# GpSimd gathers the first three items during the first stage, with their indices made ahead of the neighbour flags

**Trace summary.** How to read it: one execution, slowest core, us unless ns; L and a number is a source line. 1 busy time by engine, 2 the same in 40 slices (tenths; PEclk the granted TensorE clock), 3 DMA queues, 4 the chain that set the end, 5 groups by cost and what they waited for, 6 DMA issues and landing times. The chain is left out here.

```text
span 5162.2 us, 72321 instructions
## 1 busy us (share of the span) xinstructions
PE 3180.8 (62%) x15758; PEld 2424.3 (47%) x15758; DVE 3401.2 (66%) x11834; ACT 2870.2 (56%) x7165; POOL 3661.0 (71%) x3635
## 2 busy tenths in 40 slices
PE   3545555536662566256477746766888787777773
PEld 3545555534441444155466644444555465555552
DVE  6587555558887777467499973333677766566664
ACT  0105666638883888358357762333455566666663
POOL 5777777767775777468677717776777677777777
PEclk9555555559986988689689878888556599898987
DMA  2326777868882777446478858887677632222222
GB/s 72 78 71 207 238 240 238 241 129 250 251 250 63 223 228 224 128 149 202 137 200 223 220 158 249 224 226 206 192 210 208 182 77 73 71 73 70 71 73 60
DMA packets 821519, 862.51 MB, mean 167 GB/s; under 512 B 161544, under 2 KB 595309, under 8 KB 820667
## 3 DMA queue, kind: packets, MB, share of 16 engines
q1 hardware_dynamic: 705096, 673.45, 42.5%
q0 software_dynamic: 112896, 179.36, 15.6%
q10 hardware_dynamic: 3314, 7.36, 0.4%
HBM read 494.56 MB, written 370.75 MB: 168 GB/s over the span
## 5 line engine op out<-in xcount | busy, mean ns | idle before, releaser
L1929 POOL DMA_INDIRECT gs_xs<-t_t,kept_idx_b x392 | 369.8, 943 | 229.2 <-issue 118.9
L1035 POOL DMA_INDIRECT t_alpha<-gsm_raw,gsm_edge_idx x392 | 386.2, 985 | 165.8 <-issue 117.7
L2193 POOL DMA_INDIRECT mss_xs<-t_x,kept_idx_a x392 | 388.1, 990 | 144.8 <-issue 117.9
L2185 POOL DMA_INDIRECT out_dram<-mss_o,kept_scat_idx x392 | 395.5, 1009 | 119.4 <-issue 118.5
L534 POOL DMA_INDIRECT sort_xd<-in_x_dram,kept_dst_idx x392 | 380.1, 970 | 140.3 <-issue 118.5
L2049 POOL DMA_INDIRECT gs_xs<-t_z,kept_idx_a x392 | 379.2, 967 | 139.2 <-issue 119.2
L1598 POOL DMA_INDIRECT att_xs<-t_t,kept_idx_a x392 | 371.8, 948 | 134.2 <-issue 116.4
L1025 POOL DMA_INDIRECT gsm_raw<-t_al,kept_idx_b x392 | 378.8, 966 | 124.2 <-issue 118.9
L1227 PE MATMUL gsm_hp<-kept_w,gsm_zT 128*128 128x128 f32 x1568 | 257.8, 314 | 337.1 <-ACT gsm_zT L1093 337.1
L536 POOL DMA_INDIRECT sort_xs<-in_x_dram,kept_src_idx x392 | 379.4, 968 | 119.5 <-issue 118.6
L216 PE MATMUL gs_tp<-kept_ident,gs_xs 128*128 128x128 f32 x784 | 268.2, 361 | 267.8 <-DMA gs_xs<-t_t,kept_idx_b 146.1
(11 more groups left out here) (556 smaller groups left out, 11061.9 us busy)
## 6 DMA issues: line engine op xcount, KB each, us to landing
t_t<-sort_o SPq DMA_DIRECT2D x66, 792.0 KB
t_x<-gsm_o SPq DMA_DIRECT2D x196, 264.0 KB
sort_x<-in_x_dram SPq DMA_DIRECT2D x66, 768.0 KB
gsm_x<-t_t SPq DMA_DIRECT2D x196, 256.0 KB
t_z<-gsm_z SPq DMA_DIRECT2D x196, 256.0 KB
out_dram<-gsm_o SPq DMA_DIRECT2D x196, 256.0 KB, 3.1
t_t<-l_o SPq DMA_DIRECT2D x49, 528.0 KB, 3.1
att_own<-t_t SPq DMA_DIRECT2D x98, 264.0 KB
```

The source lines that it names most:

```text
L1035: pool.indirect_dma_start(T["alpha"], bass.IndirectOffsetOnAxis(edge_idx[:, c:c + 1], 0), raw[:, c, :], None).then_inc(scattered[u], 16)
L1929: pool.indirect_dma_start(xs[u][:, j, :], None, T["t12"], bass.IndirectOffsetOnAxis(K["idx_b"][:, c:c + 1], 0)).then_inc(gathered[u], 16)
L2185: pool.indirect_dma_start(T["out"], bass.IndirectOffsetOnAxis(K["scat_idx"][:, c:c + 1], 0), o[q % BUFS][:, j, :], None, bounds_check=N - ...
L2193: pool.indirect_dma_start(xs[q % BUFS][:, j, :], None, T["x3"], bass.IndirectOffsetOnAxis(K["idx_a"][:, c:c + 1], 0)).then_inc(gathered[q ...
```

**Timings so far.**

| what | value |
|---|---|
| time, median of 3 runs | 5165.31 us (5158.11 to 5167.69) |
| profiled execution, its own time | 5164.06 us |
| profiled execution, its span | 5162.2 us |
| GpSimd (POOL) busy | 3661.0 us, 71% |
| VectorE (DVE) busy | 3401.2 us, 66% |
| TensorE (PE) busy | 3180.8 us, 62% |
| ScalarE (ACT) busy | 2870.2 us, 56% |

**Reference program.**

```python
h = (x @ W).reshape(N, H, C)
row, col = (edge_index[0], edge_index[1])      # src, dst
s_src = jnp.einsum('nhc,hc->nh', h, a_src)
s_dst = jnp.einsum('nhc,hc->nh', h, a_dst)
alpha = jax.nn.leaky_relu(s_src[row] + s_dst[col], negative_slope=0.2)
seg_max = jax.ops.segment_max(alpha, row, num_segments=N)
...
x = _layernorm(x + _L0_gnn_ref(x, edge_index, ...), axis=-1)
```

**Patch.** GpSimd gathers items 0, 1 and 2 (24 indirect DMAs) at the end of its part of `prepare`, behind a new semaphore `idx_set`. The row tiles `xd` and `xs` and the semaphores `gathered` are made before the first stage and freed after the second. VectorE casts the source indices second, and takes the turned `srow` and `cur` and clips them to integers before it works out the neighbour flags; the three clearings of the index tiles, which are then overwritten whole, are gone. TensorE turns `srow` and `cur` first and `scat` third. The second stage's GpSimd loop starts at item 3.

```diff
@@ prepare
+            pool.wait_ge(idx_set, 1)
+            for q in range(EARLY_ITEMS):
+                gather_item(pool, A, K, early, q)
...
             link(dve.tensor_copy(cur[:], ints[:, 0, :].rearrange("p (b i) -> p b i", b=4)))
+            link(dve.tensor_copy(srow[:], ints[:, 2, :].rearrange("p (b i) -> p b i", b=4)))
+            dve.sem_inc(chunkify, 1)
             link(dve.tensor_copy(nxt[:], ints[:, 1, :].rearrange("p (b i) -> p b i", b=4)))
-            link(dve.tensor_copy(srow[:], ints[:, 2, :].rearrange("p (b i) -> p b i", b=4)))
             link(dve.memset(scat[:], 0.0))
             link(dve.memset(final[:], 0.0))
+            take(0, 2)
+            dve.wait_ge(pe_used, 2)
+            dve.tensor_scalar(K["src_idx"][:, 0:CHUNKS], srcB[:], float(N - 1), None, ALU.min)
+            dve.tensor_scalar(K["dst_idx"][:, 0:CHUNKS], K["dstB"][:], float(N - 1), None, ALU.min).then_inc(idx_set, 1)
             link(dve.tensor_tensor(same[0:rows], cur[0:rows], nxt[0:rows], ALU.is_equal))
...
-            take(0, 4)
-            for tile in (K["scat_idx"], K["src_idx"], K["dst_idx"]):
-                link(dve.memset(tile[:], 0))
+            take(2, 4)
             dve.wait_ge(pe_used, 4)
             dve.tensor_copy(K["scat_idx"][:, 0:CHUNKS], scatB[:])
-            dve.tensor_scalar(K["src_idx"][:, 0:CHUNKS], srcB[:], float(N - 1), None, ALU.min)
-            dve.tensor_scalar(K["dst_idx"][:, 0:CHUNKS], K["dstB"][:], float(N - 1), None, ALU.min)
...
-            for src in [scat, srow, cur, final, rhatR[:, 0], rhatR[:, 1], rhatR[:, 2]]:
+            for src in [srow, cur, scat, final, rhatR[:, 0], rhatR[:, 1], rhatR[:, 2]]:
                 if n > 1:
                     pe.wait_ge(pe_used, n - 1)
+                if n == 2:
+                    pe.wait_ge(chunkify, 2)
                 if n == 4:
-                    pe.wait_ge(chunkify, 2)
+                    pe.wait_ge(chunkify, 3)
...
+EARLY_ITEMS = 3
+def gather_item(pool, A, K, early, q):
+    u = q % BUFS
+    for j in range(4):
+        c = 4 * q + j
+        pool.indirect_dma_start(early["xd"][u][:, j, :], None, A["x"],
+                                bass.IndirectOffsetOnAxis(K["dst_idx"][:, c:c + 1], 0)).then_inc(early["gathered"][u], 16)
+        pool.indirect_dma_start(early["xs"][u][:, j, :], None, A["x"],
+                                bass.IndirectOffsetOnAxis(K["src_idx"][:, c:c + 1], 0)).then_inc(early["gathered"][u], 16)
@@ scores_and_sort
-            for q in range(ITEMS):
+            for q in range(EARLY_ITEMS, ITEMS):
                 t, u = q // BUFS, q % BUFS
                 wait_item(pool, xd_stored, t, u, 4, 16)
                 wait_item(pool, turned, t, u, 4)
-                for j in range(4):
-                    c = 4 * q + j
...
+                gather_item(pool, A, K, early, q)
```

More of the change, by code:

```diff
@@ L217, in accumulate_turned, with prepare @@
     return pe.matmul(out, lhsT=b, rhs=ident[:], start=False, stop=True, is_transpose=True)
-def prepare(nc, A, T, K):
+def prepare(nc, A, T, K, early):
     with ExitStack() as ctx:
@@ L268, in prepare @@
         norm_ready = sem("norm_ready")
-        chunkify = sem("chunkify")
+        chunkify, idx_set = sem("chunkify"), sem("idx_set")
         same_ready, cont_stored = sem("same_ready"), sem("cont_stored")
@@ L363, in _, with take @@
             link = chain_of(dve, chain_v)
+            blocks = [(srow, srcB[:]), (cur, K["dstB"][:]), (scat, scatB[:]), (final, K["lastB"][:])] + \
+                     [(rhatR[:, c], K["rhatB"][:, c, :]) for c in range(3)]
+            def take(first, last):
+                for n in range(first, last):
+                    dve.wait_ge(pe_done, n + 1)
+                    dve.tensor_copy(blocks[n][1].rearrange("p (r b) -> p b r", b=4), pt[n % 2][:, :, 0:rows]).then_inc(pe_used, 1)
             link(dve.memset(ints[:], PAD_ID))
@@ L390, in _ @@
             dve.sem_inc(chunkify, 1)
[L391 to L397, removed]
             dve.wait_ge(vec_loaded, 48)
@@ L455, in _ @@
                 n += 1
-            pe.wait_ge(chunkify, 3)
+            pe.wait_ge(chunkify, 4)
             pe.wait_ge(w_loaded, 16 * 12)
@@ L465, in prepare, with early_rows, scores_and_sort @@
     end_stage(nc, owned)
-def scores_and_sort(nc, A, T, K):
+EARLY_ITEMS = 3
+def early_rows(nc, ctx):
+    sb, ps, sem, sems, owned = stage_makers(nc, ctx, "early")
+    return {"xd": [sb(f"xd{u}", [P, 4, D]) for u in range(BUFS)], "xs": [sb(f"xs{u}", [P, 4, D]) for u in range(BUFS)],
+            "gathered": sems("gathered"), "owned": owned}
+def gather_item(pool, A, K, early, q):
[6 more added lines that the diff above has]
+                                bass.IndirectOffsetOnAxis(K["src_idx"][:, c:c + 1], 0)).then_inc(early["gathered"][u], 16)
+def scores_and_sort(nc, A, T, K, early):
     with ExitStack() as ctx:
         sb, ps, sem, sems, owned = stage_makers(nc, ctx, "sort")
-        xd = [sb(f"xd{u}", [P, 4, D]) for u in range(BUFS)]
-        xs = [sb(f"xs{u}", [P, 4, D]) for u in range(BUFS)]
+        xd, xs, gathered = early["xd"], early["xs"], early["gathered"]
+        owned.extend(early["owned"])
         xdT = [sb(f"xdT{v}", [P, 4, P]) for v in range(2)]
@@ L513, in scores_and_sort @@
         flip = ps("flip", [P, 2, SORTF])
-        gathered, xd_stored, turned, copied = sems("gathered"), sems("xd_stored"), sems("turned"), sems("copied")
+        xd_stored, turned, copied = sems("xd_stored"), sems("turned"), sems("copied")
         scored, al_ready, al_stored = sems("scored"), sems("al_ready"), sems("al_stored")
@@ L2441, in build @@
         K = kept(sb)
-        totals = ExitStack()
+        totals, rows = ExitStack(), ExitStack()
+        early = early_rows(nc, rows)
         for stage in STAGES[:stop]:
@@ L2450, in build @@
                 K["cont"] = sb("cont", [P, EP], mybir.dt.uint8)
-            stage(nc, A, T, K)
+            if stage is prepare or stage is scores_and_sort:
+                stage(nc, A, T, K, early)
+            else:
+                stage(nc, A, T, K)
+            if stage is scores_and_sort:
+                rows.close()
             if stage is first_layer:
```

**Outcome.** Run time stayed within half a per cent, down by 0.21%.

| what | before | after |
|---|---|---|
| time, median of 16 runs each | 5166.2 us | 5154.55 us |
| lowest to highest | 5158.11 to 5170.58 us | 5149.79 to 5159.42 us |
| ratio, with its 95% interval | | 0.9979 (0.9971 to 0.9986) |
| profiled execution, its span | 5162.2 us | 5147.6 us |

The kernel became 11.65 us faster. The predicted gain was 26 us, so more than half of it is missing.

What follows compares the result with a forecast made beforehand. The prediction took GpSimd to bound the kernel after the first stage: 24 gathers moved forward give 30 us, the first stage ends about 4 us later, net 26 us. Sum 5165.3 - 26 = 5139 us; predicted 5140 us, from 5128 to 5157.

Steps and rivals of the forecast that it cites:

- GpSimd's issue of gathers bounds the second stage.: Second stage: 392 + 392 gathers at about 1.25 us of issue each; moving 24 forward gives 30 us.
- The indices are ready at about 16.3 us.: First stage: source cast second, two turns, copies and clips bring the indices to about 16.3 us instead of 26.3 us.
- The first stage ends about 4 us later, and item 3 starts near 49 us.: Stage border: early gathers run to 46.3 us or near 47.3 us; item 3 started near 75 us before; net 26 us.
- The wait for TensorE's turns does not grow.: Second stage: the sort moves forward with the items, so GpSimd's 21.8 us wait for TensorE stays near 22 us.
- the prediction's rival: Second stage: sort's chain stays, holding TensorE until its old time plus 4 us; about 5169 us; slower had chance 0.04.
- "After that nothing but issue holds GpSimd, and the lead reaches the stage's end.": Second stage: beyond the wait for TensorE only gather issue holds GpSimd, so the 26 us lead lasts; nothing later changes.

**Why the prediction was right in its direction and wrong in its size.**

The main cause of the measured outcome: GpSimd's issue of gathers, 1.25 us each, sets the length of the second stage, so gathers moved into the idle first stage give time back; but only 11.65 us of the 26 us forecast arrived, because the first gather of item 4 then waited 11.65 us for the store of item 0. That store was issued at 64.5 us, behind two edge-list loads of 97 partitions, and took 9.8 us to land. With the three stores put ahead of those loads and nothing else changed, the kernel took 5139.87 us against 5160.9 us for the kernel before in that series, a gain of 21.0 us; with the loads cut into 96 and 1 partitions it took 5139.15 us, a gain of 21.75 us. The two edits remove the wait in different ways and give nearly the same time. The other 3.5 us of the forecast gain were lost earlier, at the end of the first stage.

Point by point:

- **GpSimd's issue of gathers bounds the second stage.** Right. The lead at item 4 (11.6 us), at the stage's last gather (11.8 us) and in the whole time (11.65 us) is the same.
- **The indices are ready at about 16.3 us.** Right: the second clip ended at 15.9 us and the first gather started at 16.20 us.
- **The first stage ends about 4 us later, and item 3 starts near 49 us.** The size was off by 4 us: item 3 started at 53.2 us. The 24 gathers took 32.8 us where the prediction had 30 to 31, as some of the first were stretched, one to 2.31 us. From GpSimd's last gather to the next stage it took 3.5 us, where VectorE's last operation had been followed by the next stage within 1.2 us. So the lead was 22.5 us and not 26 us from the start. The prediction counted all three items as gained; with two items gathered early item 3 started at 53.16 us, so the third brought nothing.
- **The wait for TensorE's turns does not grow.** Right: 21.7 us after 21.8 us. Nor did the sort hold the lead back; that was the prediction's rival, by which VectorE's sort does not move forward, TensorE is held and the kernel takes about 5169 us. Its first turn became bound by VectorE (TensorE waited 3.3 us), the next ones followed the items again, and VectorE's total wait for turns fell from 60.4 to 40.5 us. Even with the sort starting 10 us later than before, with the stores put ahead of the loads, the gain was 21.0 us.
- **"After that nothing but issue holds GpSimd, and the lead reaches the stage's end."** This is the step that failed. GpSimd waits for two things before it refills a buffer, the turn of the item four back and the store of it. Only the first was priced; the second had no row among the waits before. The store had 19 us to spare there: issued at 59.2 us, landed 7.8 us later, its buffer wanted at 86 us. The change moved the want to 63.2 us and the start of the loads' issue 8 us later, to 53.7 us, and the store landed at 74.3 us. Most of the delay was readable in the trace before: the issue of the fourth load held the sync engine for 9.11 us.

The size of the early part decides how much of this is paid. With two items gathered early instead of three, GpSimd's last gather ended at 38.6 us and VectorE's last operation at 40.9 us, the next stage began at 42.4 us, and the wait for the store was 2.90 us. That kernel took 5143.22 us against 5160.9 us, a gain of 17.7 us. The cut of the loads alone, without early gathers, was worth nothing (5161.18 us against 5160.9 us): its worth was seen only together with the change.

What stays open: why the border behind GpSimd's last gather took 3.5 us was not tried. The data of that gather moved for the most part between 49.5 and 50.0 us, and nothing moved from 50.5 us on, so this movement covers at most 1.5 us of it. The stores put first and only two items gathered early were not tried together.

**What to carry to other kernels.**

When work of one engine is moved earlier, list every wait of that engine in the code and compute for each when it will be wanted and when it will be met, also for those with no row in the trace, as their slack was only hidden. Check what else is first in the queue that meets them: a one-time load that was harmless can stand exactly in front. Move no more than fits into the idle time of the receiving stage, since a barrier passes any overrun on to all engines: here the third item gained GpSimd nothing and started the others' second stage 10 us later.

**What the runs showed of the hardware.**

- **Loads of 97 partitions moved at the share of one DMA engine of 16.** While they were nearly alone the DMA share was 0.07 at 25 GB/s. Two such loads and two small ones kept the lists from VectorE until 73.9 us, and the sync engine was held 9.23 us at an issue. As 96 + 1 partitions the lists were there at 57.4 us and no issue of a load took over 0.32 us.
- **A store in the same queue lands late behind such loads.** The first of the 256 KB stores of items 0 to 2 took 9.8 us behind the loads; ahead of them the three took 2.5 us (median).
- **Some gathers were slower beside VectorE operations with two inputs.** GpSimd was busy 2.31 us with one gather while VectorE squared the 128x1536 vectors, and 1.25 and 1.43 us with two beside three multiplications of 128x512, against 0.94 us for most. Beside a reciprocal of 3.35 us, with one input, the gathers took 0.94 us:

```profile
18.90 1.76 DVE L407 TENSOR_TENSOR prep_sq<-prep_vec 128x1536 f32<-128x1536 f32 x1
...
19.16 2.31 POOL L491 DMA_INDIRECT early_xd<-in_x_dram,kept_dst_idx  x1 [0.30 <-issue]
...
24.80 3.35 DVE L415 RECIPROCAL prep_rinv<-prep_rnorm 128x512 f32<-128x512 f32 x1
...
26.07 0.94 POOL L491 DMA_INDIRECT early_xd<-in_x_dram,kept_dst_idx  x1 [0.30 <-issue]
```

The Trainium skill ("GPSIMD Engine Reference", section "Key points") says that GpSimd shares its SBUF interfaces with VectorE and contends with operations that have two SBUF inputs. The rows of this trace agree, but no run took a VectorE operation away to prove it.
